# Time mix: an accumulating DMA in place of a GpSimd addition

### Which function is being tuned?

```python
xa = _ln(x, ln1_w, ln1_b)
sx = jnp.concatenate([state[:, 1:2] - xa[:, :1], xa[:, :-1] - xa[:, 1:]], axis=1)
xxx = jnp.tanh((xa + sx * maa_x) @ maa_w1).reshape(b, l, 5, DM)
xxx = jnp.einsum('blfd,fde->blfe', xxx, maa_w2)
xm = xa[:, :, None] + sx[:, :, None] * (maa_stack + xxx)
xk, xw, xv, xr, xg = (xm[:, :, j] for j in range(5))
w = jnp.exp(-jnp.exp(time_decay + jnp.tanh(xw @ td_w1) @ td_w2)).reshape(b, l, h, s_)
r = (xr @ Wr.T).reshape(b, l, h, s_)
k = (xk @ Wk.T).reshape(b, l, h, s_)
v = (xv @ Wv.T).reshape(b, l, h, s_)
g = jax.nn.silu(xg @ Wg.T)
...
def step(s, rkvw):
    r_t, k_t, v_t, w_t = rkvw
    a = k_t[..., :, None] * v_t[..., None, :]
    out = jnp.einsum('bhi,bhij->bhj', r_t, u * a + s)
    s = a + w_t[..., :, None] * s
    return (s, out)
```

### What does the change do?

POOL no longer computes the sum: it issues a DMA from SBUF to SBUF that adds the normed x to the mix in place. Each of the five mixes has a semaphore of its own, which the DMA raises on completion; those that waited for the addition now wait for it.

```diff
-                rstd, added, paired, multiplied, w_pair, r_decayed, cvp, z_made = [
-                    sig(f"C_{n}") for n in ("rstd", "added", "paired", "multiplied", "w_pair", "r_decayed", "cvp", "z")]
+                added = [sig.dma(f"C_added{i}", True) for i in range(NMIX)]
+                rstd, paired, multiplied, w_pair, r_decayed, cvp, z_made = [
+                    sig(f"C_{n}") for n in ("rstd", "paired", "multiplied", "w_pair", "r_decayed", "cvp", "z")]
...
                     def previous(f):
                         if f:
-                            SP.wait_ge(*added(NMIX * f))
+                            for i in range(NMIX):
+                                SP.wait_ge(*added[i](f))
                         load_column0(xaT, f, 1, ld_prev)
...
                         elif s in (8, 9):
                             c2 = s - 8
-                            PE.wait_ge(*added(NMIX * b + 1))
+                            PE.wait_ge(*added[0](b + 1))
...
                         elif s in (24, 25):
                             c2 = s - 24
-                            PE.wait_ge(*added(NMIX * b + 5))
+                            PE.wait_ge(*added[4](b + 1))
...
                     def normed_in(b):
                         if b:
-                            ACTE.wait_ge(*added(NMIX * b))
+                            for i in range(NMIX):
+                                ACTE.wait_ge(*added[i](b))
...
                     def add(b, i):
                         POOL.wait_ge(*mixed(10 * b + 2 * i + 2))
-                        POOL.tensor_tensor(mf[i % 3][:, :, :], mf[i % 3][:, :, :], xaT[:, :, 1:T + 1], ALU.add).then_inc(*added.inc())
+                        POOL.dma_start(mf[i % 3][:, :, :], xaT[:, :, 1:T + 1], accum_op=ALU.add).then_inc(*added[i].inc())
```

More of the change, by code:

```diff
@@ L908, in front @@
                         elif s == 11:
-                            PE.wait_ge(*added(NMIX * b + 2))
+                            PE.wait_ge(*added[1](b + 1))
                             PE.wait_ge(*(cv(2 * b) if b else mixed(10 * b + 1)))
@@ L926, in front @@
                         elif s == 16:
-                            PE.wait_ge(*added(NMIX * b + 3))
+                            PE.wait_ge(*added[2](b + 1))
                             if b:
@@ L934, in front @@
                             c2 = s - 21
-                            PE.wait_ge(*added(NMIX * b + 4))
+                            PE.wait_ge(*added[3](b + 1))
                             PE.wait_ge(*(zn(2 * o + c2 + 1) if o >= 0 else w_log(2 * b + c2 + 1)))
```

### What does the profiler show before the change?

How to read it: one execution, slowest core, us unless ns; L and a number is a source line. 1 busy time by engine, 2 the same in 40 slices (tenths; PEclk the granted TensorE clock), 3 DMA queues, 4 the chain that set the end, 5 groups by cost and what they waited for, 6 DMA issues and landing times. The chain is left out here.

```text
span 4784.4 us, 68948 instructions
## 1 busy us (share of the span) xinstructions
PE 4022.5 (84%) x24992; PEld 3265.9 (68%) x24992; DVE 2554.3 (53%) x5804; ACT 1772.0 (37%) x4451; POOL 2492.5 (52%) x2090
## 2 busy tenths in 40 slices
PE   5989986787589998989985688858988884999999
PEld 4777775776466666666663576747777763999998
DVE  4666764222267777787875444436666663122121
ACT  3666663222112222222222222226666663333332
POOL 2766763111168888888886344416676761111110
PEclk8999998888788999898986788879999996999999
DMA  4454442112244445454443211134444432000000
GB/s 120 112 125 120 116 121 84 54 57 66 74 108 122 135 117 135 124 131 119 139 111 114 72 53 49 45 98 107 111 112 114 118 94 95 27 19 27 18 27 18
DMA packets 312930, 431.54 MB, mean 90 GB/s; under 512 B 69808, under 2 KB 217776, under 8 KB 312592
## 3 DMA queue, kind: packets, MB, share of 16 engines
q1 hardware_dynamic: 305680, 401.96, 31.7%
q0 software_dynamic: 6912, 25.17, 1.3%
HBM read 267.64 MB, written 58.72 MB: 68 GB/s over the span
## 5 line engine op out<-in xcount | busy, mean ns | idle before, releaser
L1292 POOL TENSOR_TENSOR C_V<-C_S,C_rT 128x1024 f32<-128x1024 f32 x256 | 552.4, 2158 | 125.5 <-DVE C_S L1228 125.3
L657 POOL TENSOR_SCALAR E_s<-E_s,E_rsum 128x256 f32<-128x256 f32 x512 | 471.8, 938 | 225.1 <-DVE E_rsum L631 225.1
L657 POOL TENSOR_SCALAR A_s<-A_s,A_rsum 128x256 f32<-128x256 f32 x512 | 467.9, 931 | 232.0 <-DVE A_rsum L631 230.3
L1888 DVE TENSOR_TENSOR F_hp_lo<-F_h,F_hp_hi 128x512 fp32r<-128x512 f32 x128 | 88.6, 692 | 496.5 <-ACT F_hp_hi L1863 496.3
L1228 DVE TENSOR_TENSOR_SCAN C_S<-bank,C_K 128x512 f32<-128x512 f32 x256 | 310.9, 1214 | 47.7 <-POOL C_K L1302 38.4
L455 ACT ACTIVATE A_s<-A_s,A_smin 128x256 f32<-128x256 f32 x512 | 256.1, 501 | 208.6 <-DVE A_smin L545 198.4
L455 ACT ACTIVATE E_s<-E_s,E_smin 128x256 f32<-128x256 f32 x512 | 256.1, 501 | 206.4 <-DVE E_smin L545 197.1
L1217 DVE TENSOR_TENSOR C_V<-C_V,vbank 128x1024 f32<-128x1024 f32 x256 | 308.0, 1203 | 18.8 <-DMA C_V<-act_vT 18.6
L1302 POOL TENSOR_TENSOR C_K<-C_V 128x508 f32<-128x508 f32 x256 | 273.6, 1069 | 55.3 <-DVE C_V L1217 55.2
L954 PE MATMUL bank<-C_V,C_gather 128*32 128x256 f32 x2048 | 187.1, 430 | 87.7 <-DVE C_yT L1236 64.2
L545 DVE CUSTOM_DVE_ANT_0 E_s<-vbank,E_mb 128x256 f32<-128x256 f32 x512 | 194.4, 416 | 65.8 <-PE vbank L350 65.7
(11 more groups left out here) (390 smaller groups left out, 12620.4 us busy)
## 6 DMA issues: line engine op xcount, KB each, us to landing
C_V<-act_vT SPq DMA_DIRECT2D x256, 512.0 KB
A_Qs<-A_QKp_hi SPq DMA_DIRECT2D x128, 128.0 KB, 2.5
A_Ks<-A_QKp_hi SPq DMA_DIRECT2D x128, 128.0 KB, 2.5
E_Ks<-E_QKp_hi SPq DMA_DIRECT2D x128, 128.0 KB, 2.5
E_Qs<-E_QKp_hi SPq DMA_DIRECT2D x128, 128.0 KB, 2.5
A_raw<-in_ctx SPq DMA_DIRECT2D x16, 512.0 KB, 4.1
A_whole<-in_xT SPq DMA_DIRECT2D x16, 512.0 KB, 5.1
A_Qs<-A_QKp_lo SPq DMA_DIRECT2D x64, 128.0 KB, 2.5
```

The costliest lines, as they stand in the source:

```text
L657: POOL.tensor_scalar(sm[h % NS][:, t, :], sm[h % NS][:, t, :], rsum_t[:, t, h:h + 1], None, ALU.mult).then_inc(*normed.inc())
L1292: POOL.tensor_tensor(Vk[N % NV][:, :, :].rearrange("p j (t e) -> p j t e", e=2), Sx[N % NX][:, :, :, None].broadcast_to([P, JQ, TP, 2]), r ...
L1888: DVE.tensor_tensor(hp[n % NH][1][:, :, :], hf[n % 2][:, :, :], hp[n % NH][0][:, :, :].bitcast(F32), ALU.subtract).then_inc(*lo_h.inc())
```

### How fast was the old version?

| what | before |
|---|---|
| time, median of 3 runs | 4799.01 us (4795.38 to 4803.19) |
| the profiled execution: its own time | 4786.11 us |
| the profiled execution: span of the core | 4784.4 us |
| busy: PE, DVE, ACT, POOL | 84%, 53%, 37%, 52% |
| first and last POOL addition of a mix | 1305.3 and 2520.4 us |
| POOL additions of a mix | 80, 174.6 us busy |
| DMA packets, bytes | 312930, 431.54 MB |

### Faster or slower?

Change in run time: +5.9%.

The changed kernel takes 5073.93 us (median of 4 runs, 5071.02 to 5081.06). The kernel before took 4797.19 us on the same occasions (4 runs). The ratio is 1.0589, with a 95% interval of 1.0562 to 1.0616: slower by 277 us, or 17 us in each of the 16 turns of the time mix.

The account below looks back on a forecast made before the run. No engine alone bounds the time mix; PE, POOL and DVE (73, 69 and 64 of 80 us) wait in turn. Relief of -30 to -55 us and PE's waits of +65 to +95 give about +30: 4828 us, between 4750 and 4915.

Parts of the forecast that it names:

- relief of 30 to 55 us: POOL in the time mix: about 5 us less work a batch, of which 2 to 3.5 us reach the period.
- waits of PE for 65 to 95 us: PE ahead of Wr and Wg: waits for the DMA's landing, of which 4 to 6 us a batch come through.
- landing of 6 to 8 us: Accumulating DMA of each mix: time to land, 6 to 8 us in place of 2.2 for the add.
- slack of 2.6 us: Mix for Wr: add ends at 1875.9, PE takes it up at 1878.5; PE would wait 2 to 4 us.
- hidden behind other idle time: PE's waits for Wr and Wg: some hides behind other idle time, 4 to 6 us a batch come through.
- late one for part of each turn: POOL in the time mix: late for only part of a batch, as DVE waits for zT and C_K 5.5 us.
- best case, 4755 us: Strongest way to the other side: landing of only 4 us or so, PE's waits unchanged, POOL's relief comes through; faster: chance 0.34.
- issue cost: POOL: five DMA issues a batch in place of five adds, 0.8 to 1.4 us each.

### Why was the prediction right or wrong?

The prediction was 4828 us (4750 to 4915), from a relief of 30 to 55 us and waits of PE for 65 to 95 us. Measured were 5073.93 us. The direction was right; the size was wrong by a factor of nine (some 30 us slower forecast, 277 measured). Small slips in its sums do not matter beside that: the middles of its two ranges add up to 38 us, not 30, and a landing of 6 to 8 us against the 4.8 us between the start of the addition and Wr gives a wait of 1.2 to 3.2 us, not 2 to 4.

**The main cause** is that the accumulating DMA lands too late for the matmul by Wr, which is next in PE's fixed order, and the whole loop stands still until it lands. At that place it landed 18.2 us after its issue (median), where GpSimd's addition had taken 2.18 us. PE waited 188.7 us there in 16 turns. With only this one of the five mixes added by DMA the kernel was 204 us slower than before, of 277. With this one and the mix for Wg added by GpSimd again, and the other three by DMA, it was 68 us slower, with 63.7 us of wait left ahead of Wv.

**The landing time was mis-sized.** The prediction took 6 to 8 us for every mix, from a store on quiet queues (3.2 us) and a mean DMA load of 0.48. The median was 12.1 us. Two things were missed. First, the source is four runs of 1024 bytes a partition, and the accumulating DMA goes out as 528 packets, where a plain copy of the same data has 144. With the source read as one run of 4096 bytes the packets fell to 144, the landing at Wr from 18.2 to 11.6 us, and the kernel to 4971.91 us. Second, a mean DMA load of 0.48 was read as room on every engine. At Wr's mix the loads of v alone hold 50 to 52% of the 16 engines. While they do, half of the DMA's packets pass within 5 us of the issue, and the other half starts only 6 to 7 us after it and then goes one for one with those of the loads. This fits eight engines that are wholly taken by the loads. With the loads of v cut to a sixteenth, the median landing was 5.5 us.

**The waits of PE were put at the wrong place.** The prediction gave Wr a slack of 2.6 us and Wg none, and forecast 2 to 4 us of wait a turn at Wr, 4 to 5 us at Wg and none at Wv. Measured were 11.8 us at Wr (188.7 / 16), 0.1 us at Wg and 2.9 us at Wv. Wg's DMA is issued while PE still stands at Wr, and lands in that wait. Wv had about 5 us of slack in the trace before (median of 15 turns, from the end of the addition), which a landing of 10 us uses up. With the loads of v cut short, where the landing was 5.5 us, the waits were indeed 0.8 us a turn at Wr and 3.2 us at Wg (51.4 / 16). So the order of the waits was right for a short landing, and the late one turned it round.

**The wait was not hidden behind other idle time; it grew.** The prediction let only a part of the waits through. Over the runs with this DMA, the kernel lost 1.07 to 1.30 times what PE waited for it (277 against 237 us in the changed kernel, 204 against 172 with one mix alone, 68 against 64 with three). PE was busy for 0.9 of the time before, so it has little room to catch up. Its granted clock fell to 0.50 in the pause, and its busy time grew by 69 us for the same matmuls.

**The relief of GpSimd was worth nothing.** The prediction took 30 to 55 us off for it; its step that GpSimd is the late one for part of each turn, so that 2 to 3.5 us of about 5 us taken off it come through, failed. With the five additions nearly removed (9.3 us less a turn) and no DMA, the kernel took 4786.51 us against 4794.8, ratio 0.9986 (0.9969 to 1.0002). DVE's waits for GpSimd turned into waits of GpSimd for DVE and of DVE for PE. PE stood idle for 33 us less, but its granted clock in the time mix was 0.86 in place of 0.89, and it was busy for 33 us more. So the prediction's best case, 4755 us through a short landing and this relief, was out of reach. Even with the landing at 5.5 us (the loads of v cut short), the kernel was 87 us slower than before.

**The issue cost held:** 0.8 to 1.4 us was forecast, 1.29 us measured.

What stays open: at the moment of Wr a DMA of few bytes in 144 packets still takes 9.3 us, against 2.7 us for the same one two mixes earlier. The loads of v hold 51.4% of the engines then, against 13.6%. Why the second half of the packets starts only 6 to 7 us after the issue, before it goes one for one with the loads, was not tried.

### What carries over to other kernels?

When an operation of an engine is replaced by a DMA, count how long it is from the issue to the first use at the tightest place, not on average, and read the DMA load in that very stretch, queue by queue: a share of one half can mean that half of the engines have no room. A DMA in many small packets pays for each of them in queueing once another queue is full, so make its runs long, or issue it where few loads are under way. Before giving up latency for relief of an engine, cut the work short in place and see whether the relief moves the time at all; here a busy share of 0.86 (689.9 us of 800) did not mean that it would.

### What did the runs show of the hardware?

- A DMA from SBUF to SBUF over four runs of 1024 bytes a partition had 528 packets with accumulation and 144 without; over one run of 4096 bytes it had 144 with accumulation.
- GpSimd's issue took 1.29 us with 528 packets and 0.79 to 0.87 us with 144, for 64 bytes a piece as for 4096.
- At equal packets the adding cost 0.3 us of landing (11.6 against 11.3 us).
- Beside a full queue of loads with 4096 bytes a packet, packets of 64 bytes passed one for one with them (187 and 188 in 6 us), and each further packet on an engine cost 0.27 us of landing.
- The loads of v, with a leading dimension of 8, held 50 to 53% of the 16 engines where they were dense, with and without the accumulating DMA (51.1% in the kernel before, 52.2% in the changed one).
- Beside the accumulating DMAs, GpSimd's multiplication took 2245 ns in place of 2158, and its pair sum 1130 in place of 1069. In the run with 144 packets as a copy they were at 2154 and 1088, with 144 accumulating packets of 4096 bytes at 2180 and 1093, with 528 of 64 bytes at 2256 and 1131. So the multiplication slows with the number of packets more than with the bytes; how was not tried.
